# Four more places for low result rows in the last stretch of an attention and mixture-of-experts kernel

## The edit

`AHEAD` goes from 8 to 12. The tensors that only phase 1 uses are cut out of one block `attic` of 16 KB a partition. In phase 3 that block serves as four places of 4 KB. The low places were four halves of `z` and `images` 16 to 19. They are now the halves of `z`, `images` 16 to 21 and two of the block. The high places were `images` 20 and 21, the two `f_tm` and `images` 22 and 23. They are now two of the block, the two `f_tm`, and `images` 22 and 23. So there are twelve low and still six high places.

```diff
-AHEAD = 8
+AHEAD = 12
+ATTIC = 4
...
-        wqk = sb("wqk", [P, 2 * INNER])
-        wout = sb("wout", [P, GROUPS, C])
-        wvT = sb("wvT", [P, GROUPS, C])
+        attic = sb("attic", [P, ATTIC * TOKENS])
+        taken = [0]
+
+        def early_only(*shape):
+
+            at = taken[-1]
+            taken.append(at + math.prod(shape))
+            part = attic[:, at:taken[-1]]
+            return part if len(shape) == 1 else part.rearrange("p (a b) -> p a b", b=shape[1])
+
+        wqk = early_only(2 * INNER)
+        wout, wvT = (early_only(GROUPS, C) for i in range(2))
...
-        gram, mmat = sb2("gram", [P, C]), sb2("mmat", [P, C])
+        gram, mmat = ([early_only(C) for par in range(2)] for i in range(2))
...
-        scT, abd = (sb2(n, [P, GROUPS, P]) for n in ("scT", "abd"))
-        wouts = sb2("wouts", [P, GROUPS, C])
+        scT, abd = ([early_only(GROUPS, P) for par in range(2)] for i in range(2))
+        wouts = [early_only(GROUPS, C) for par in range(2)]
...
-        slots += [images[:, n, :] for n in range(IMAGES, BUFFERS + E * W_IMAGES)]
-        low = slots[0:AHEAD]
-        high = slots[AHEAD:AHEAD + W_IMAGES] + [t[:, :, :].rearrange("p s r -> p (s r)")[:, 0:TOKENS] for t in f_tm] + slots[AHEAD + W_IMAGES:]
+        slots += [images[:, n, :] for n in range(IMAGES, BUFFERS + (E - 1) * W_IMAGES)]
+        slots += [attic[:, i * TOKENS:(i + 1) * TOKENS] for i in range(ATTIC)]
+        slots += [t[:, :, :].rearrange("p s r -> p (s r)")[:, 0:TOKENS] for t in f_tm]
+        slots += [images[:, n, :] for n in range(BUFFERS + (E - 1) * W_IMAGES, BUFFERS + E * W_IMAGES)]
+        low, high = slots[0:AHEAD], slots[AHEAD:]
```

More of the change, by code:

```diff
@@ L118, in build @@
         w2h, w2l = (weights[:, :, i * HID:(i + 1) * HID].rearrange("p e (k c) -> p e k c", c=C) for i in range(2, 4))
-        wqk = sb("wqk", [P, 2 * INNER])
-        wout = sb("wout", [P, GROUPS, C])
-        wvT = sb("wvT", [P, GROUPS, C])
+        attic = sb("attic", [P, ATTIC * TOKENS])
[7 more added lines that the diff above has]
+        wout, wvT = (early_only(GROUPS, C) for i in range(2))
         wg = sb("wg", [P, E])
         gamma, beta, slope, lift = (sb(n, [P, 1]) for n in ("gamma", "beta", "slope", "lift"))
-        fold, centre, ident_wg = sb("fold", [P, P]), sb("centre", [P, P]), sb("ident_wg", [P, SPAN])
+        fold, centre, ident_wg = early_only(P), early_only(P), early_only(SPAN)
         bgB, rankB, regionB = (sb(n, [P, E]) for n in ("bgB", "rankB", "regionB"))
@@ L127, in build @@
         temp, tq = sb("temp", [P, GROUPS]), sb("tq", [P, GROUPS])
-        ident, ones, before, other_head = (sb(n, [P, P]) for n in ("ident", "ones", "before", "other_head"))
+        ident, ones = (sb(n, [P, P]) for n in ("ident", "ones"))
+        before, other_head = (early_only(P) for i in range(2))
         onesR, beforeR, identR, maskR = (sb(n, [P, P], F32R) for n in ("onesR", "beforeR", "identR", "maskR"))
```

## The computation

```python
x = x + _L0_conv_ref(_ln_c(x), L0_conv_ln_gamma, L0_conv_ln_beta, L0_conv_W_qkv, L0_conv_temperature, L0_conv_W_out, L0_conv_b_out, 8)
t = _to_tokens(x)
t = t + _L0_ffn_ref(_ln_t(t), L0_ffn_Wg, L0_ffn_bg, L0_ffn_W1, L0_ffn_b1, L0_ffn_W2, L0_ffn_b2)
x = _from_tokens(t, x)

# the core of _L0_ffn_ref
top_w, top_i = jax.lax.top_k(gate_logits, TOP_K)
top_w = jax.nn.softmax(top_w, axis=-1)
w_dense = jnp.sum(jax.nn.one_hot(top_i, E, dtype=xf.dtype) * top_w[..., None], axis=1)
for e in range(E):
    h = jax.nn.gelu(xf @ W1[e] + b1[e], approximate=False)
    out = out + w_dense[:, e:e + 1] * (h @ W2[e] + b2[e])
```

## Where the time went without the edit

| what | before |
|---|---|
| time, median of 3 runs | 892.12 us (891.75 to 895.64) |
| the profiled execution: its own time, its span | 892.36 us, 890.6 us |
| busy share of the span: PE, DVE, ACT, POOL | 81%, 74%, 60%, 63% |
| chain that ended last, by engine | PE 53%, DVE 17%, POOL 12%, DMA 8%, issue 7% |
| 818 to 833 us: PE busy, DMA share, GB/s | 14.25 of 15.00 us, 0.93, 335 |
| 833 to 842 us: DVE busy, DMA share, GB/s | 3.88 of 9.00 us, 0.90, 335 |
| 842 to 860 us: DVE busy, DMA share, GB/s | 16.96 of 18.00 us, 0.99, 376 |
| 860 to 883 us: DVE busy, DMA share, GB/s | 14.11 of 23.00 us, 1.01, 411 |
| 883 to 891 us: DVE busy, DMA share, GB/s | 3.50 of 8.00 us, 0.49, 199 |

### Its profile

One profiled execution on the slowest core, in us unless ns is written; L12 is line 12 of the kernel. 1 busy time (PEld: TensorE's weight loads), 2 busy tenths in 40 slices (PEclk: granted clock), 3 DMA queues, 4 the chain that ended last, 5 costly groups with the idle time before them and its releaser, 6 DMA issues.

```text
span 890.6 us, 16974 instructions
## 1 busy us (share of the span) xinstructions
PE 721.1 (81%) x4193; PEld 660.7 (74%) x4193; DVE 663.1 (74%) x2164; ACT 534.8 (60%) x1195; POOL 560.9 (63%) x555
## 2 busy tenths in 40 slices
PE   5677776777767562199999999999999999999654
PEld 4566555666555441199999999999999899999643
DVE  3588888888778684277777777777777777777675
ACT  3556655565546432077877777777777777777200
POOL 1037777777777777776666767666677666666500
PEclk9888998789898865599999999999999999999865
DMA  6144645344352322432325243233522622245898
GB/s 201 44 139 147 198 133 183 102 148 134 115 173 77 127 69 79 154 94 80 121 78 160 88 133 114 84 117 124 166 90 76 207 88 80 79 147 197 326 409 339
DMA packets 55639, 125.10 MB, mean 140 GB/s; under 512 B 13337, under 2 KB 29506, under 8 KB 55586
## 3 DMA queue, kind: packets, MB, share of 16 engines
q1 hardware_dynamic: 32162, 77.28, 27.1%
q0 software_dynamic: 17088, 35.69, 11.6%
q10 hardware_dynamic: 6336, 11.54, 3.6%
HBM read 65.49 MB, written 58.97 MB: 140 GB/s over the span
## 4 chain that ended last, share of the span: by engine, by line
PE 53%; DVE 17%; POOL 12%; DMA 8%; issue 7%; ACT 2%; SPq 1%; DVEq 0%; POOLq 0%; ACTq 0%
POOL rows L1228 11%; PE pR L445 7%; PE pM L450 6%; PE pM L452 6%; PE pM L451 6%; DMA f_tm<-outs 4%; PE pT L452 3%; PE pT L450 3%; PE pT L451 3%; PE pX L452 3%; PE pX L451 3%; PE pX L450 3%; DVE stats L824 3%; DMA outs<-y_tm,orow 2%; DMA xg<-rows 2%
## 5 line engine op out<-in xcount | busy, mean ns | idle before, releaser
L1250 POOL DMA_INDIRECT outs<-y_tm,orow x276 | 305.4, 1107 | 148.2 <-DVE y_tm L1152 82.9
L1228 POOL DMA_INDIRECT rows<-f_tm,slot x256 | 250.8, 980 | 132.6 <-issue 78.5
L1124 DVE TENSOR_TENSOR hl<-t_cm,hh 128x768 fp32r<-128x768 f32 x184 | 176.6, 960 | 47.5 <-ACT hh L766 44.3
L450 PE MATMUL pM<-hh,weights 128*128 128x384 f32 x368 | 127.4, 346 | 0.0
L452 PE MATMUL pM<-hh,weights 128*128 128x384 f32 x368 | 123.3, 335 | 0.0
L451 PE MATMUL pM<-hl,weights 128*128 128x384 f32 x368 | 123.2, 335 | 0.0
L756 ACT ACTIVATE t_cm<-pT,cols 128x384 f32<-128x384 f32 x184 | 97.0, 578 | 41.0 <-PE pT L452 41.0
L756 ACT ACTIVATE t_cm<-pX,cols 128x384 f32<-128x384 f32 x184 | 96.8, 573 | 0.0
L766 ACT ACTIVATE hh<-t_cm 128x768 fp32r<-128x768 f32 x92 | 78.0, 847 | 29.9 <-PE pM L452 25.0
L1112 DVE TENSOR_TENSOR xl<-pR,xh 128x384 fp32r<-128x384 f32 x92 | 51.2, 556 | 30.2 <-ACT xh L747 29.7
L771 ACT ACTIVATE y_cm<-pM,cols 128x384 f32<-128x384 f32 x92 | 53.7, 584 | 27.7 <-PE pM L452 27.7
(11 more groups left out here) (201 smaller groups left out, 1590.7 us busy)
## 6 DMA issues: line engine op xcount, KB each, us to landing
xg<-rows SPq DMA_DIRECT2D x92, 199.5 KB
images<-in_x SPq DMA_DIRECT2D x32, 512.0 KB, 4.2
images<-outs SPq DMA_DIRECT2D x18, 512.0 KB, 10.4
x2d<-images SPq DMA_DIRECT2D x16, 512.0 KB, 4.2
images<-x2d SPq DMA_DIRECT2D x16, 512.0 KB, 6.4
out<-images ACTq DMA_DIRECT2D x16, 512.0 KB, 7.8
rows<-z SPq DMA_DIRECT2D x16, 399.0 KB, 3.6
outs<-y_tm,orow POOLq DMA_INDIRECT x276
```

What stands on the lines that cost most here:

```text
L450: pe.matmul(dst, ah, bh, start=start, stop=False)
L1124: ve.tensor_tensor(hl[half][:, :], h[half][:, 0:HALF * TILE], hh[half][:, :].bitcast(F32), ALU.subtract)\
L1228: po.indirect_dma_start(rows[:, :], bass.IndirectOffsetOnAxis(ap=slot[par][:, k, s:s + 1], axis=0), f_tm[par][:, s, :], None).then_inc(row ...
L1250: po.indirect_dma_start(outs[:, :], bass.IndirectOffsetOnAxis(ap=orow[j][:, s:s + 1], axis=0), y_tm[j][:, s, :], None).then_inc(outs_sent[ ...
```

## Measured

Change in run time: -0.8%.

| what | before | after |
|---|---|---|
| time, median of 4 runs each | 893.06 us (891.75 to 895.64) | 884.32 us (883.06 to 885.88) |
| ratio, 95% interval | | 0.992 (0.9898 to 0.9942) |
| profiled execution: its time, its span | 892.36, 890.6 us | 883.78, 882.0 us |
| DMA share and GB/s, start of the adds to last add | 0.98, 385 | 1.03, 410 |

The kernel is faster by 0.8%: 0.008 x 892 is about 7.1 us, with an interval of 5.2 to 9.1 us. The changed kernel timed again beside other runs of before gave 884.29 us for 891.84 us, a ratio of 0.9918 (0.9899 to 0.9938), 7.3 us.

The account below looks back on a forecast made before the run. The prediction took the stretch from about 850 us to 880 us to be bound by DMA. It summed 892.1 - 5.0 for the moved loads + 0.3 for the gaps + 0.3 for the scatters = 887.7 us, range 885.0 to 891.5.

Parts of the forecast that it names:

- bound by DMA and not by VectorE: After the feed-forward turns, from about 850 us: transfers run at 412 to 422 GB/s and VectorE, at 2.35 us an image, waits.
- two troughs: Slices at 827 to 833 and 838 to 847 us, below 421 GB/s, can take nearly all of the four loads' 2.1 MB.
- The gaps take 0.8 and 1.3 MB: Room against 421 GB/s in the slices of 827 to 833 us and 838 to 847 us, together 2.1 MB.
- a discount: About 0.3 us taken off the 5.0 us gain, for slices around 827 to 847 us not filled well.
- The cap: Four low loads moved ahead of the first high load gain only what fills gaps, 5.0 us for 2.1 MB.
- A load is priced at the full rate: The four moved low loads, 2.1 MB, were valued at 421 GB/s, 5.0 us together.
- The scatters of the last expert: Ahead of the adds: the longer train of loads delays their start by about a microsecond, costing 0.3 us at the end.
- The strongest danger: Scatters land so late that last turns and start of adds slip 5 us and more: about 897 us; chance of slower 0.06.
- The image stretch and the layout are neutral: The image stretch keeps its work and its order, only addresses differ; no term in the sum.

## Looking back

### Why the prediction was right in its direction and mechanism, and short in its size

The main cause: four loads of low result rows, 2.1 MB, go out ahead of the last stretch's adds, where DMA had idle time, and no longer share the load queue with the high rows while the adds wait for them. The forecast was 887.7 us, with a range from 885.0 to 891.5. The changed kernel took 884.32 us (884.29 us in a second comparison), a gain of 7.1 to 7.3 us by the ratio, for 4.4 us forecast; the medians lie 0.7 us under the range. From the start of the adds to the end the kernel took 52.2 us before and 46.0 and 44.9 us in the two traces of the changed kernel. With everything of the change kept but the time of these four loads, it took 52.3 us, and the kernel 892.05 us, a ratio of 0.9986 (0.9972 to 1.0001) to before.

- *From about 850 us on the last stretch is bound by DMA and not by VectorE, which needs 2.35 us for an image.* Right for the kernel before from 859.86 us on, where VectorE first waits for rows; from the start of the adds to the last add DMA moved 385 GB/s, and VectorE was busy 33.6 of 44.5 us. From 842.86 to 856.46 us the adds came 2.3 us apart without a wait, so there VectorE set the pace, in the kernel before too. The 2.35 us were read from a row that holds the adds of two images. It is luck that an image's own two operations also take 2.26 to 2.35 us from add to add. That pace is the limit again in the last nine microseconds of adds of the changed kernel.
- *The moved loads fill two troughs, at 827 to 833 us and at 838 to 847 us.* Right. The first trough (300 and 255 GB/s) is gone and the second (270, 254 and 272 GB/s) has shrunk to 345 and 365 GB/s. The order in which they fill was seen with ten low places in place of twelve, so that only two loads go out earlier: the first trough was gone (413 and 413 GB/s), the second was still there (285, 226 and 316 GB/s), and 1.9 us were gained. With the four new places given to high rows instead, whose four extra loads went out at 837.5 to 839.4 us, as the adds began, 1.5 us were gained.
- *The gaps take 0.8 and 1.3 MB, and four loads are worth 5.0 us at most, 4.7 us after a discount.* This is the term that was mis-sized. From the start of the adds to the end the two traces gained 6.2 and 7.4 us, and by the ratio the two comparisons gained 7.1 and 7.3 us. The first trace splits up so: 18.74 - 17.62 = 1.12 MB fewer are left when the adds start, where 0.8 MB were forecast; at 421 GB/s they are 2.7 us. And of what 421 GB/s could move from there to the end, 52.22 x 421 less 18.74 MB is 3.24 MB unused before, and 45.99 x 421 less 17.62 MB is 1.74 MB after: 1.50 MB more filled, or 3.6 us, for a forecast of 1.3 MB. The two filled gaps come to 2.6 MB, more than the four loads hold. The cap left out the idle time behind the last add. The last adds now come closer together, so more of their stores are left when the last add starts: 7.46 x 244 is 1.82 MB, and 1.97 MB in the second trace, for 1.59 MB before. After the last add the core then moved 244 and 288 GB/s for 207, and only 7.46 x (421 - 244) = 1.32 MB stay unused there in the first trace, for 1.65 MB before. That is 0.33 MB of the 0.5 MB by which the two gaps exceed the four loads; the other 0.2 MB (0.5 us) are not assigned to a cause.
- *A load is priced at the full rate, 1.25 us.* This is how the cap was reached. Once stores run, the load queue has half of the rate, by what the traces show. Of the kernel before, between 860 and 870 us, the queue of the loads (q1) and that of the stores (q10) moved (columns: packets, MB, share of 16 engines):

```profile
q1 hardware_dynamic: 608, 2.20, 53.9%
q10 hardware_dynamic: 553, 2.00, 49.0%
```

  At about 211 GB/s a load takes 2.5 us, and an image with both loads 5.0 us: which is the distance of the adds at 859.86, 864.82 and 869.78 us. An image that needs only its high rows then keeps up with VectorE's pace nearly at once. The changed kernel has one distance of 5.0 us (857.90 to 862.90 us), with ten low places there are three. That fits the worth of the second two loads, 4.3 to 5.4 us (50.28 less 45.99 and 44.86 us), but not that of the first two, 1.9 us, which is less than two loads at the full rate. Priced at 2.5 us each, the four loads would come to 10 us, where 6.2 to 7.4 us were measured, so the half rate is an upper bound here. No run changed the stores, so that the shared rate sets the distance of 5.0 us is read from the traces and not tested. The Trainium skill says in DMA: Bandwidth & Descriptors, section Queues, rings and completion order, that each DMA engine takes the queues that have work for it in turn; by that rule two busy queues with packets of the same size get about equal parts, and the trace agrees, with packets of 3.6 KB on both and 2.20 and 2.00 MB.
- *The scatters of the last expert land later and cost 0.3 us.* Not seen. VectorE's wait for a scatter ahead of its last scaling of results was 3.60 us, for 3.96 us before. The adds started at 836.01 and 835.74 us in the changed kernel, and without any earlier load at 838.38, 838.50, 838.59 and 836.25 us. The strongest danger that was named, a slip of 5 us and more, didn't come up.
- *The image stretch and the layout are neutral.* Right, within the noise. With the tensors in the block but the old places for rows the ratio was 1.0003 (0.9987 to 1.0019).

What stays open: the two traces of the changed kernel have the earliest starts of the adds, and the early start of one kernel without the earlier loads shows that scatter between executions reaches that far. Whether some part of these 2 us belongs to the change can't be told from so few traces. The eight runs of the changed kernel took 882.37 to 885.88 us, and the two traced ones, at 882.37 and 883.78 us, are the fastest and the third fastest, which speaks for scatter. The measured gain doesn't need it: what is gained after the start of the adds, 6.2 to 7.4 us, lies within the measured 5.2 to 9.1 us.

### What to carry to other kernels

When a stretch is bound by DMA, look at the rate by slices for idle time ahead of it, and move the loads whose data is ready earliest into it. Price a moved load between two bounds: by the rate of all engines, and by the rate that its queue has where it came from, which beside a busy queue of stores was half. Here the first gave 5.0 us and the second 10 us, and 6.2 to 7.4 us were measured. Count the idle time at the end of the kernel among the gaps too. And expect the worth of such loads to be uneven: here the first two filled a trough, and only the next two took away the waits of the adds, so a half-sized change brought a third of the gain.

### What the runs showed of the hardware

- Loads and stores that were issued from two engines (SyncE and ScalarE) shared the rate about evenly when both had work: 2.20 and 2.00 MB in 10 us of the kernel before. In the changed kernel, from 864 to 874 us:

```profile
q10 hardware_dynamic: 619, 2.24, 55.0%
q1 hardware_dynamic: 540, 1.94, 47.5%
```

- The sum of the two keeps at 412 to 424 GB/s over the saturated slices of the kernel before and the changed one. The Trainium skill puts a core that streams alone at about 425 GB/s (HBM Reference, section Specifications (TRN2)); the slices agree.
- A high DMA share doesn't mean a high rate. In the slices from 838 to 847 us the kernel before showed shares of 0.7 and more (the digits 7, 8 and 9) at 254 to 272 GB/s, and the changed kernel, with four more loads sent ahead, moved 345 to 415 GB/s in the first 8 us of its adds. The GB/s row told the idle capacity, and the share did not.
